# The first group's softmax maxima are joined, split, turned and spread in the front end instead of the attention

## The edit

Join, split, turn, lift and spread of group 0 become steps of the front end's plan (`top_join`, `top_split`, `top_rows`, `top_lift`, `top_spread`, the last a DMA that ScalarE issues); the attention's plan starts with them done, and the buffers they use are made in the front end. The constant rows of the third and fourth q and k buffers are copied from the first buffers, row by row, and no longer loaded from other sources. Loads of the values count on a semaphore of their own, which the first product with the values waits for, and the first logits no longer do. The counts of the joins and splits that later groups wait for are shifted by one. The plans' ranks and weights have other values, so that the order of the work changes in both blocks.

```diff
-CONSTS, MAIN_LOADS, REST_LOADS = 6, 14, 5
+CONSTS, MAIN_LOADS, REST_LOADS = 6, 14, 4
...
-HOLD = 0.21
+HOLD = 0.26
...
-SKEW = {"stats0": 847, "turn0": -344, "xTh": -2711, "xTl": 287, "f0": -4410, "bias": 1818, "x1": 1109, "stats1": -606,
+SKEW = {"stats0": 704, "turn0": -239, "xTh": -2315, "xTl": 622, "f0": -4418, "bias": 1604, "x1": 808, "stats1": -741,
...
+    op("DVE", 100, MAX_RANK + 20, ("top_join", 0), ("mxr", FRONT_UNITS - 1))
+    op("POOL", 1180, MAX_RANK - 300, ("top_split", 0), ("top_join", 0))
+    op("PE", 300, MAX_RANK - 300, ("top_rows", 0), ("top_split", 0), ("const", 2), ("mxr", FRONT_UNITS - 2))
+    op("ACT", 260, MAX_RANK - 300, ("top_lift", 0), ("top_rows", 0))
+    op("ACT", 1640, MAX_RANK - 300, ("top_spread", 0), ("top_lift", 0), tail=1600)
...
+                elif kind == "top_rows":
+                    after(pe, seen, ("top_split", 0), ("mxr", NU - 2), ("mxr", NU - 1))
+                    flat = top_mpart[:, :, :, :].rearrange("p e s n -> p (e s n)")
+                    for k in range(3):
+                        mm = pe.matmul(low[1][32 * k:32 * (k + 1), 0:P], flat[:, 32 * k:32 * (k + 1)],
+                                       scr["t_identb"][:, :], start=True, stop=True)
...
+                if kind == "top_spread":
+                    after(act, seen, ("top_lift", 0), ("gap", 0))
+                    for e in range(2):
+                        mine, _, at = heads_of(e)
+                        act.dma_start(early_q[0][at + NPART:at + NREST, mine, :].rearrange("p h (i q) -> p (h i) q", q=P),
+                                      top_mrows[48 * e:48 * (e + 1), :]).then_inc(s_top, 16)
+                    continue
...
+                elif kind == "top_lift":
+                    after(act, seen, ("top_rows", 0))
+                    i = nc.scalar.copy(top_mrows[:, :], low[1][0:3 * GH * QT, 0:P])
...
+                elif kind == "top_join":
+                    after(dve, seen, *(("mxr", n) for n in range(NU)))
+                    i = V.tensor_tensor(top_mx[:, 0, :, :], mxc[:, 0, :, 0:QT], mxc[:, 0, :, QT:2 * QT], ALU.min)
...
+                elif kind == "top_split":
+                    after(pool, seen, ("top_join", 0))
+                    flat = top_mx[:, 0, :, :].rearrange("p (e h) i -> p e (h i)", e=2)
+                    rest_ = top_mrest[:, :].rearrange("p (e n) -> p e n", e=2)
+                    link(pool.tensor_copy(top_mpart[:, :, 0, :], flat))
+                    link(pool.tensor_tensor(rest_, flat, top_mpart[:, :, 0, :], ALU.subtract))
+                    link(pool.tensor_copy(top_mpart[:, :, 1, :], rest_))
+                    i = pool.tensor_tensor(top_mpart[:, :, 2, :], rest_, top_mpart[:, :, 1, :], ALU.subtract)
...
-LATE = {"DVE": 5.19, "ACT": 0.2, "idle": 36.19, "switch": 8.21}
-LEAN = {"rows": -2000.0, "max": 240, "pair": -63, "weigh": 556, "out": -924}
+LATE = {"DVE": 7.11, "ACT": 0.16, "idle": 34.67, "switch": 8.21}
+LEAN = {"rows": -2000.0, "max": -174, "pair": -80, "weigh": 604, "out": -660}
...
-FIRST_LOAD, SECOND_LOAD, FIRST_VALUES, RESIDUAL_LOAD = 0, 9000, 5000, 13000
+FIRST_LOAD, SECOND_LOAD, FIRST_VALUES, FIRST_SPREAD, RESIDUAL_LOAD = 0, 9000, 6500, 1000, 13000
...
-               "rows": [(t, 0) for t in range(GROUPS)],
+               "rows": [(t, 0) for t in range(1, GROUPS)],
...
-    maxima_in(0)
+    pl.done["join", 0, 0] = 0.0
+    pl.done["spread", 0, 0] = FIRST_SPREAD - SPREAD
...
+def copy_constants(eng, q, k, q_of, k_of, done):
+
+    for rows in (slice(NMAIN, HALF), slice(DEPTH, DEPTH_MASKED)):
+        eng.dma_start(q[rows, :, :], q_of[rows, :, :]).then_inc(done, 16)
+    for e in range(2):
+        mine, main, rest = heads_of(e)
+        for rows in (slice(main, main + NPOS), slice(rest + NPART, DEPTH_MASKED if rest else HALF),
+                     slice(DEPTH, DEPTH_MASKED) if e else slice(NMAIN, HALF)):
+            eng.dma_start(k[rows, mine, :], k_of[rows, mine, :]).then_inc(done, 16)
...
             for t in range(EARLY):
-                load_values(sp, scr, v[t], t, s_rest[t])
+                load_values(sp, scr, v[t], t, s_values[t])
             for s_stored, all_of_it in scr["stored"]["qkv"]:
                 sp.wait_ge(s_stored, all_of_it)
+            sp.wait_ge(s_const[0], N_CONST[0])
             for t in range(EARLY, BUFS):
-                for n, zeros in ((q[t], q[0]), (k[t], k[0])):
-                    sp.dma_start(n[NMAIN:HALF, :, :], zeros[NMAIN:HALF, :, :]).then_inc(s_const[t], 16)
-                load_constants(sp, a, scr, q[t], k[t], s_const[t])
+                copy_constants(sp, q[t], k[t], q[0], k[0], s_const[t])
             sp.wait_ge(s_m[0], 32)
             for t in range(EARLY, BUFS):
                 load_keys(t)
-                load_values(sp, scr, v[t], t, s_rest[t])
+                load_values(sp, scr, v[t], t, s_values[t])
...
+                if r == 0:
+                    pe.wait_ge(s_values[t % BUFS], 16 * (t // BUFS + 1))
```

More of the change, by code:

```diff
@@ L219 @@
 PLACES = [(0, 0), (1, 0)] + [(b, n) for b in range(OWN) for n in range(1, QPB)]
-LOADER, LOADS = ("SP", "ACT"), {"keys", "rests"}
+LOADER, LOADS = ("SP", "ACT"), {"keys", "rests", "top_spread"}
 FIRST_BATCH = [m for m, (b, n) in enumerate(PLACES) if b == 0]
@@ new lines @@
+SKEW = {"stats0": 704, "turn0": -239, "xTh": -2315, "xTl": 622, "f0": -4418, "bias": 1604, "x1": 808, "stats1": -741,
+        "x1n": 982, "turn1": -63, "x1h": -5037, "x1T": -2895, "gap": 1856, "vt": 1069, "lat": -925, "latp": -1156,
+        "vst": 2392, "root": -933, "const": -235, "x1st": 1626, "sqr": 1067, "kv": 124, "gate": 646, "marks": 545,
+        "again": 2170, "relu": 2716, "mix": -200, "var": -1066, "re": 15, "ksl": -407, "x": 122, "mid": -1100,
+        "st": 2927, "vb": 1510, "mixh": 833, "mrows": -1138, "rests": -997, "k": -280, "q": -677, "kk": -955,
+        "whi": 416, "r": 72, "mst": 461, "hi": -2798, "sqf": -2856, "more": 2601, "lo": 171, "brows": -1348,
+        "wsum": -55, "wcen": -1401, "sub2": 556, "sub1": -1339, "x1l": -2136, "keys": 2289, "qbd": -2674, "pbd": 513,
+        "mxp": -405, "mxr": 306, "dev1": -1287, "lora": 191, "dif": -1043, "wlo": -1426, "sq": 894, "small": -565,
+        "mixl": -981, "pvp": 197, "cen": -555, "qkp": -371, "ffn": 34, "fst": -592, "pick": -903, "xn": 404,
+        "v": -12, "dev0": 130, "top_join": 384, "MAXR": 806}
@@ L594, in prepare @@
         mxc = keep("t_mxc", [P, 2, GH, 2 * QT])
+        top_mrows = keep("t_mrows", [3 * GH * QT, P], BF16)
+        top_mpart = keep("t_mpart", [P, 2, 3, GH // 2 * QT], BF16)
+        top_mrest = keep("t_mrest", [P, GH * QT])
+        top_mx = keep("t_mx", [P, 2, GH, QT])
+        s_top = scr["t_s_top"] = early.enter_context(nc.semaphore("t_m_in0"))
         scr["t_s_const0"] = early.enter_context(nc.semaphore("t_const0_in"))
@@ L1866, in ready @@
             ready = pl.when("spread", t, 0) + SPREAD if x == 0 else 0.0
-            if t == 0 and x == 0:
-                ready = max(ready, FIRST_VALUES)
             n = NQ * t + r - SLOTS
@@ L1875, in ready @@
             c = KEY_QUADS[x][1]
+            if t == 0 and x == 0:
+                ready = max(ready, FIRST_VALUES)
             if KEY_QUADS[x][0] == 0 and t + c > 0:
@@ L1898, in plan @@
     rank = 0
-    for u in range(FRONT_UNITS):
+    for u in range(NU):
         pl.done["max", 0, u] = 0.0
-    maxima_in(0)
+    pl.done["join", 0, 0] = 0.0
+    pl.done["spread", 0, 0] = FIRST_SPREAD - SPREAD
     def cost(kind, x):
@@ L2032, in attend @@
         mxc = scr["t_mxc"]
[L2033 to L2036, removed]
+        mx = scr["t_mx"]
+        mrest = scr["t_mrest"]
+        mpart = scr["t_mpart"]
+        mrows = scr["t_mrows"]
         ow_hi = sb("t_ow_hi", [P, 2, D], FP32R)
@@ L2059, in attend @@
         s_rest = scr["t_s_rest"] + [sem(f"t_rest_in{n}") for n in range(EARLY, BUFS)]
+        s_values = [sem(f"t_values_in{n}") for n in range(BUFS)]
         N_CONST = [16 * (CONSTS * EARLY + 3)] * EARLY + [16 * (CONSTS + 2)] * (BUFS - EARLY)
@@ L2071, in attend @@
         s_mp = sem("t_split_step")
-        s_m = [sem(f"t_m_in{n}") for n in range(BUFS)]
+        s_m = [scr["t_s_top"]] + [sem(f"t_m_in{n}") for n in range(1, BUFS)]
         s_res, s_shift = sem("t_res_in"), sem("t_res_shifted")
@@ L2157, in _ @@
                     sp.wait_ge(s_pv, NQ * (t + 1))
-                    load_values(sp, scr, v[t % BUFS], t + BUFS, s_rest[t % BUFS])
+                    load_values(sp, scr, v[t % BUFS], t + BUFS, s_values[t % BUFS])
                 elif what == "residual":
@@ L2191, in transposed_max @@
             def transposed_max(t, n):
-                pe.wait_ge(s_mp, SPLITS * (t + 1))
+                pe.wait_ge(s_mp, SPLITS * t)
                 banks_free("rows", t, 0)
@@ L2333, in largest @@
                 dve.wait_ge(s_a, n + 1)
-                if first_max[t] == n and t > 1:
-                    dve.wait_ge(s_join, t - 1)
+                if first_max[t] == n and t > 2:
+                    dve.wait_ge(s_join, t - 2)
```

(9 more changed lines are left out.)

## The computation

```python
def _L1_attn_ref(x, q_w, q_b, kv_w, kv_b, o_w, o_b):
    Bx, Tx, Cx = x.shape                       # 16, 1024, 256; NH = 16, HD = 16
    q = (x @ q_w + q_b).reshape(Bx, Tx, NH, HD).transpose(0, 2, 1, 3)
    kv = (x @ kv_w + kv_b).reshape(Bx, Tx, 2, NH, HD).transpose(2, 0, 3, 1, 4)
    k, v = (kv[0], kv[1])
    att = jnp.einsum('bhqd,bhkd->bhqk', q, k) * (1.0 / np.sqrt(HD))
    att = att + build_alibi_bias(NH, Tx)[None]
    causal = jnp.tril(jnp.ones((Tx, Tx), dtype=bool))
    att = jnp.where(causal[None, None], att, -jnp.inf)
    att = jax.nn.softmax(att, axis=-1)
    y = jnp.einsum('bhqk,bhkd->bhqd', att, v)
    y = y.transpose(0, 2, 1, 3).reshape(Bx, Tx, Cx)
    return y @ o_w + o_b
...
x = x + _L0_attn_ref(xn, ...) + _L0_ffn_ref(xn, ...)
xn = _layernorm(x, axis=-1)
x = x + _L1_attn_ref(xn, ...) + _L1_ffn_ref(xn, ...)
```

## Baseline

| | |
|---|---|
| time, median of 3 runs | 439.97 us (438.88 to 440.2) |
| the profiled execution | 444.15 us; span of its slowest core (core 5) 442.4 us |
| spans of the cores 0 to 7 | 429.7, 435.9, 433.6, 433.5, 429.4, 442.4, 435.7, 437.8 us |
| busy on core 5 | PE 91%, DVE 77%, ACT 62%, POOL 38% |
| barrier between the blocks, core 5 | 203.8 us from the span's start |

### Profiler output for the unedited kernel

The page is one execution under the profiler, slowest core; times in us unless marked ns, Lnnn a source line. Parts: engine busy times, 40 slices in busy tenths (PEclk is TensorE's granted clock), DMA queues, the critical chain, the costliest instruction groups (busy, mean ns, idle before and its releaser), DMA issues.

```text
span 442.4 us, 9671 instructions; the slowest of 8 cores (429.4 to 442.4 us)
## 1 busy us (share of the span) xinstructions
PE 402.6 (91%) x3737; PEld 257.3 (58%) x3737; DVE 338.9 (77%) x641; ACT 272.1 (62%) x590; POOL 166.7 (38%) x291
## 2 busy tenths in 40 slices
PE   8897899997869999985798799999999999999995
PEld 8676779996757999963333334334434343464345
DVE  3376898998797876998598499999999898930032
ACT  1053568896275767640474487767776687559960
POOL 8061135543153735421113133854134141342860
PEclk9879989997798999996599699999999999999998
DMA  7831113343213447793489860703416000035002
GB/s 91 238 83 28 49 51 98 98 121 98 71 59 111 146 91 203 149 259 96 78 169 193 146 202 10 165 5 88 85 44 130 3 1 4 1 106 183 2 1 96
DMA packets 50422, 42.62 MB, mean 96 GB/s; under 512 B 10170, under 2 KB 42932, under 8 KB 50324
## 3 DMA queue, kind: packets, MB, share of 16 engines
q1 hardware_dynamic: 48524, 40.21, 37.6%
q10 hardware_dynamic: 1852, 1.80, 1.9%
HBM read 26.08 MB, written 15.01 MB: 93 GB/s over the span
## 4 chain that ended last, share of the span: by engine, by line
PE 38%; ACT 6%; DVE 4%; issue 3%; ACTq 1%; DMA 1%
PE t_y L2242 13%; PE t_r L2226 12%; PE t_a L188 7%; ACT t_prob L2288 6%; DVE t_mxc L212 3%; PE t_a L2210 3%; PE t_a L193 1%; DMA t_q<-t_mrows 1%; ACTq L2305 1%; PE t_r L2251 1%; PE t_a L2226 1%; PE t_r L2255 0%; DVE t_ysw L2350 0%; DVE t_o L2372 0%; DVE t_mx L2344 0%
## 5 line engine op out<-in xcount | busy, mean ns | idle before, releaser
L2288 ACT ACTIVATE t_prob<-t_r 128x512 f32<-128x512 f32 (+2 forms) x278 | 135.7, 585 | 55.0 <-PE t_r L2226 54.5
L212 DVE TENSOR_REDUCE t_mxc<-t_a 128x2 f32<-128x1024 f32 (+3 forms) x133 | 148.8, 1157 | 20.7 <-PE t_a L193 15.5
L2226 PE MATMUL t_r<-t_q,t_k 122*128 122x128 bf16 (+1 forms) x502 | 81.8, 285 | 8.2 <-issue 4.2
L2242 PE MATMUL t_y<-t_prob,t_v 128*32 128x512 f32 (+3 forms) x768 | 77.6, 503 | 0.1
L2418 POOL TENSOR_SCALAR_AFFINE_SELECT t_prob<-t_prob 128x512 f32<-128x512 f32 x64 | 40.3, 634 | 93.1 <-ACT t_prob L2288 92.9
L2226 PEld LDWEIGHTS t_r<-t_q,t_k 122*128 122x128 bf16 (+1 forms) x502 | 35.2, 100 | 49.6 <-ACT t_prob L2288 27.6
L188 PE MATMUL t_a<-t_k,t_q 51*128 51x128 bf16 (+3 forms) x504 | 52.0, 284 | 4.2 <-DVE t_mxc L212 2.3
L188 PEld LDWEIGHTS t_a<-t_k,t_q 51*128 51x128 bf16 x504 | 19.2, 96 | 48.5 <-DVE t_mxc L212 23.5
L2242 PEld LDWEIGHTS t_y<-t_prob,t_v 128*32 128x32 f32 x768 | 18.0, 110 | 24.2 <-issue 16.1
L1663 POOL TENSOR_TENSOR f_rstd<-f_ve,f_neghalf 128x2 f32<-128x2 f32 x16 | 12.5, 778 | 48.4 <-DVE f_ve L1315 48.4
L2350 DVE STREAM_TRANSPOSE t_ysw<-t_y 128x512 f32<-128x512 f32 x16 | 11.3, 709 | 22.3 <-PE t_y L2242 22.2
(11 more groups left out here) (294 smaller groups left out, 840.2 us busy)
## 6 DMA issues: line engine op xcount, KB each, us to landing
scr_q<-f_part SPq DMA_DIRECT2D x16, 192.0 KB, 2.5
scr_k<-f_part SPq DMA_DIRECT2D x16, 192.0 KB, 3.1
t_q<-scr_q SPq DMA_DIRECT2D x42, 64.0 KB
t_k<-scr_k SPq DMA_DIRECT2D x42, 64.0 KB
t_q<-scr_q SPq DMA_DIRECT2D x14, 192.0 KB, 5.0
t_k<-scr_k SPq DMA_DIRECT2D x14, 192.0 KB, 5.5
scr_values<-f_v SPq DMA_DIRECT2D x8, 272.0 KB, 3.6
t_v<-scr_values SPq DMA_DIRECT2D x8, 272.0 KB, 5.2
```

Source lines behind the costliest of these rows:

```text
L212: return V.tensor_reduce(out, data, AX.X, ALU.max, negate=True)
L2226: mm = pe.matmul(bank_of("pair", t, x)[:, at * w + lo:at * w + hi], k[z][0:depth, head, j * P:(j + 1) * P], q[z][0:depth, head, q0 + lo:q0 ...
L2242: mm = pe.matmul(ybank[32 * h:32 * h + 32, q0 - 512 * c:q0 - 512 * c + w], v[t % BUFS][:, (j * GH + h) * VW:(j * GH + h) * VW + 32], prob[ ...
L2288: nc.scalar.activation(prob[:, at % SLOTS, h0:h0 + m, 0:w], bank_of("pair", t, x)[:, 0:m * w].rearrange("p (h n) -> p h n", h=m), ACT.Exp) ...
```

## A guess before measuring

The prediction took a chain of waits across the border between front end and attention to bound the kernel. It summed 440.0 - 5 (earlier first logits) + 1 (full transfers, late second spread) = 436.0 us, range 430.5 to 442.0.

## Measured

Change in run time: -0.91%.

| | before | after |
|---|---|---|
| time, median | 440.37 us | 436.21 us (434.23 to 438.58) |
| ratio to before, 95% interval | | 0.9909 (0.9885 to 0.9933) |
| profiled execution, span of its slowest core | 442.4 us (core 5) | 432.5 us (core 6) |
| median of the cores' spans | 434.7 us | 431.9 us |

The kernel is 0.9% faster, some 4 us. (440.37 is the median of 12 runs timed beside those after; the 439.97 above was of the first three.) Ratios are taken over the fast runs, without those in which a die ran at a lower clock, and can differ by about 0.1% from the quotient of the medians. The two profiled executions lie far apart: the one before took 444.15 us, 3.8 above the median of its kernel, and the one after 434.23 us, the lowest of its twelve.

What follows compares the result with a forecast made beforehand.

Steps and rivals of the forecast that it cites:

- What bounds the border between front end and attention: From VectorE's last maximum to the first logits: a chain of waits, 9.5 us, while TensorE has little to do.
- The barrier comes later: At the front end's end: ScalarE must issue the spread first, so the barrier comes at 207.2, 3.4 us later.
- The fear that went with it: Behind the barrier: second group's maxima start 3.4 us later, the 2 us won at the logits are lost: 441.5; slower: 0.20.
- First logits 5 us earlier: At the attention's start: a middle of about 5 us earlier for the first group's logits.
- two cases: First logits: 2 us earlier if the last maximum stays, up to 8 if maxima go ahead of other VectorE work.
- Less 1 us for the second group's spread: Second group's logits: 1 us of gain taken off, as transfers are full and its spread already lands late.
- The separate semaphore of the values: At the first logits: takes little off the path itself, but an earlier start needs it; no size of its own.
- The copies of the constants: Row copies for the third and fourth q and k buffers: take little off the path themselves; no size given.

## Looking back

### Why the prediction was right, and what was wrong inside it

**The cause of the measured outcome.** The kernel went from 440.37 to 436.21 us (ratio 0.9909, interval 0.9885 to 0.9933), and two parts of the change carry it. One is the new order of the work in the front end, set by its planner's numbers. It ends VectorE's last maximum about 2 us earlier (median over the cores 198.85 and 199.81 in the two kernels with the old order, 196.40 to 197.87 in the six with the new one); given to the kernel before by itself, it made 437.06 us (0.9937, interval 0.9912 to 0.9962). The other is the chain from the last maximum to the first logits: join, split, turn, lift and the transfer that spreads the maxima into the q operand. Ahead of the barrier, and with the loads of the values on a semaphore of their own, it starts the first logits 6.7 us behind the last maximum and no longer 9.4; with the old planner numbers it made 438.24 us (0.9947, interval 0.9915 to 0.9980). Each part alone is faster than before, clear of noise. How they add up is not shown by the times: 0.91% together against 0.63% and 0.53%, with intervals that overlap. That both are at work in the whole change is read from the traces, which show both shifts.

**What bounds the border between front end and attention: right.** I named the chain of waits from the last maximum to the first logits. In the kernel before, every core's first logits waited 1.9 to 2.6 us for the spread; after, on none of the eight cores. TensorE's busy time in 188 to 228 did not change (31.4 us, median of the cores, both times), so the gain is not less idle time in that stretch. What changed is what the busy time was worth: the mean granted clock in it rose from 0.79 to 0.87, and work behind it began earlier. By those two numbers, 40 us times 0.08 is 3.2 us at full clock, an estimate that counts idle time too.

**The barrier comes later: right, and 0.8 us more than put.** I estimated the barrier 3.55 us behind the last maximum (join, split, turn, lift and the issue of the spread by ScalarE), 3.4 us later than before. Measured from the last maximum to the attention's first matmul: 0.48 us before, about 4.7 after, so 4.2 us later. My sum had the durations. On core 6 the chain up to the end of the issue took 3.84 us, so the hops between the four engines cost 0.3 us; the larger part left out is the barrier itself, 0.94 us from the end of the issue to the first matmul. The fear that went with it, that a later barrier eats the gain and ends at 441.5, did not come true: with the old front-end order the barrier was 5.2 us later than before and the kernel still 0.53% faster.

**First logits 5 us earlier: right in size, for a reason I had only half, and with luck.** They came 5.1 us earlier by the median core (208.26 to 203.12). I had two cases, 2 us with the last maximum unmoved and up to 8 with the maxima put ahead of other work, and took a middle. Neither is what happened, so that the middle fits is luck. So is the scale: I read the rows of one core whose last maximum came 4.7 us behind the median core's (203.55 against 198.85), and from that slowest core to the slowest one after, the first logits moved by 9.9 us (213.01 to 203.12). The chain gave 2.7 us, not 2, as the turn came 1.54 us behind the join and not 3.15 (the queue of maxima and warming matmuls on TensorE was gone), and as the spread no longer held TensorE up at the logits. The other 2.4 us are the front end's earlier end in these two profiles; profiles of kernels with the same front-end numbers differ by up to 1.5 us there, so about 2 is all that can be said. The chain stayed last all the same: VectorE has nothing to do for 5.63 us behind its join. So the order helped by making the front end shorter, not by hiding the chain. The prediction gave this part no term of its own; alone it gave 0.63%, against 0.53% for the chain alone, which is no difference clear of noise.

**Less 1 us for the second group's spread: about right in size.** The second group's first logits came 4.4 us earlier, 0.7 less than the first group's. TensorE waited 2.7 to 4.4 us there on all cores, with the transfer engines at a share of 1.01 to 1.09 in 225 to 250. Before, three cores waited 0.8 us or less, at shares of 0.82 to 0.87, and kept the clock at 1.00 in that window; after, it is 0.86 to 0.93 on all eight. So this wait is what is left to attack at the border. The trace names nothing that ends it ("issue" in its bracket); that it is the spread is read from the program, and that the loads of the third and fourth buffers slow it is argued from the two standing together. Neither was tried. The gain at the end, 4.2 us on the slowest core, is close to the 4.4, but in these two profiles the median core ended only 2.7 us earlier (434.7 to 431.9), so the start of the logits was not passed on one for one. TensorE was idle for 2.3 us in 300 to 400, against 1.1 before; why was not tried.

**The separate semaphore of the values: the direction right, the size far off.** I wrote that it takes little off the path and that an earlier start needs it. With the values counted again on the first logits' semaphore the kernel took 442.54 us, 1.0031 of before (0.9993 to 1.0070): the whole gain gone, for a wait of 0.66 to 1.67 us. The step that failed is the pricing of a wait by its length. The wait fell where TensorE had just begun to work again at the half clock. On core 2 it lasted 1.17 us, and the granted clock stayed at 0.50 past 212, where without the wait it had risen before 208. With four matmuls whose result nobody reads put into that wait, and the logits no earlier, the kernel took 438.30 us (0.9952, interval 0.9926 to 0.9978): 0.8 of the 1.2 points came back. The mean clock in 188 to 228, median of the cores, was 0.79 with the wait, 0.87 with it filled and 0.87 without it. So a good half of the wait's cost was the clock, shown by a run that changed nothing else. The Trainium skill, "TensorE: Matmul & The Clock Gate", section "HAM oscillation — how this bites in real kernels", describes a kernel in which waits for operands throttle the clock again so that the compute behind each starts cold. This trace agrees in kind, with the difference that the clock was low already and the wait kept it there.

**The copies of the constants: right, no part of it.** With the constants of the third and fourth buffers loaded as before, the kernel took 437.27 us and kept its gain (0.9911 beside 0.9909).

**What stays open.** All four sets of the change's planner numbers without the chain made the kernel slower than before (443.98 us, 1.0074), though the front end's numbers alone made it faster (437.06 us, 0.9937). So the attention's numbers are bad for the arrangement with the chain behind the barrier; where behind 240 their time goes was not followed up. Nor was it measured what they are worth with the chain in front.

### What to carry to other kernels

When a chain of small steps on four engines stands at the border of two stages, starting it before the barrier can pay even if it holds up the barrier: here the barrier came 4.2 us later behind the last maximum, and the first logits 2.7 us earlier behind it. Once such a start is moved forward, look again at every other thing that the first operation waits for: here a load that had been hidden before (the values) would have taken back the whole gain. And price a short wait by what TensorE's clock does behind it, not by its length; where the wait can't be avoided, a few matmuls that nobody reads are worth trying.

### What was not expected of the hardware

A wait of about 1 us (0.66 to 1.67) just after TensorE had resumed cost 1.2 points of ratio, over 5 us. On core 2 the clock was at 0.50 for all of 200 to 212 with it, and back at full level within 204 to 208 without it. In the eight traces the granted clock only took two levels, 0.50 and 1.00 (1.2 and 2.4 GHz); a mean between them is a window in which it switched. The Trainium skill, "TensorE: Matmul & The Clock Gate", section "What's actually happening", names the same two levels. Before TensorE rose to full, it had been busy on core 2 from the attention's start at 200.74 into the window 204 to 208 without a gap; in the run with the wait, the gap stood at 203.9 to 205.1 and the rise came in 212 to 216. By the clock's records of all eight cores, the rise came 3.2 to 6.4 us behind the attention's first matmul in the kernel after, 6.5 to 13.1 us with the wait, and 3.0 to 6.2 us with the wait filled.
